# Cross-attention maxima carried in the query stack instead of in separate selection products

## The edit

The two rows of `ka` and `kst` behind the stack of 96 are used. ScalarE, after copying the maxima of a chunk to `maxT`, issues a DMA that writes these 16 rows into rows 96 and 97 of `ka` (one row for even, one for odd heads of each slot; the VectorE reduction writes its maxima in the matching order). Rows 96 and 97 of `kst` are filled once with ones at the keys of the even and the odd head. A weights product then has 98 rows and is the only one per bank; the 16 products with `pick` go. The products of chunk 0's first four banks are issued behind the first two score blocks of chunk 1 instead of ahead of them, and the third score block ahead of the sums. Row 96 of `ka` is later wanted as ones by the self-attention, so its load with ones is issued after all weights products.

```diff
@@ sync
-            sp.wait_ge(fills_made, FILL_ROWS)
-            sp.dma_start(ka[MAX_ROW:MAX_ROW + 1]..., ones[:]).then_inc(ones_in, 16)
             sp.dma_start(w_p0[:], t["w_p0"]).then_inc(wp_in, 16)
...
             stack(1, range(NG), q_high, q_low)
+            sp.wait_ge(fills_made, FILL_ROWS)
+            for c in range(NC):
+                sp.wait_ge(st_full[c], NP)
+            sp.dma_start(ka[MAX_ROW:MAX_ROW + 1]..., ones[:]).then_inc(ones_in, 16)
@@ tensor, weights(c, p)
                 pe.wait_ge(ka_in[c][k], 16 * len(MOVED))
-                nc.tensor.matmul(ps[:, WEIGHT_BANKS[c][p], :], kst[0:MAX_ROW, slot, :],
-                                 ka[0:MAX_ROW, slot, c * CH:(c + 1) * CH], start=True, stop=False)
                 if p == 0:
-                    pe.wait_ge(maxT_ready[c], 1)
-                nc.tensor.matmul(ps[:, WEIGHT_BANKS[c][p], :], pick[:, p, :], maxT[:, c, :], start=False,
+                    pe.wait_ge(max_in[c], 16)
+                nc.tensor.matmul(ps[:, WEIGHT_BANKS[c][p], :], kst[0:MAX_ROW + 2, slot, :],
+                                 ka[0:MAX_ROW + 2, slot, c * CH:(c + 1) * CH], start=True,
                                  stop=True).then_inc(st_full[c], 1)
@@ tensor, order
+            for i in range(2):
+                scores(1, i)
             for p in range(PB):
                 weights(0, p)
-            for i in range(2):
-                scores(1, i)
+            scores(1, 2)
             pe.wait_ge(vbd_ready, 1)
             pe.wait_ge(fills_made, FILL_SUMS)
             sum_weights(0, 0)
             attend(0, 0)
-            scores(1, 2)
             for p in range(PB, PB + 2):
                 weights(0, p)
             scores(1, 3)
@@ vector, maximum(c, i)
-                nc.vector.tensor_reduce(negmax[:, c, i, :],
-                                        ps[:, k:k + 2, :].rearrange("p d (h k) -> p (d h) k", k=LK),
+                nc.vector.tensor_reduce(negmax[:, c, i, :].rearrange("p (e k d) -> p d k e", e=2, d=DB),
+                                        ps[:, k:k + 2, :].rearrange("p d (k e n) -> p d k e n", e=2, n=LK),
                                         AX.X, ALU.max, negate=True).then_inc(max_done[c], 1)
@@ scalar, take_maxima(c)
                 nc.scalar.activation(maxT[0:H, c, :], bank(c, 2)[0:H], ACT.Copy).then_inc(maxT_ready[c], 1)
+                act.wait_ge(maxT_ready[c], 1)
+                act.dma_start(ka[MAX_ROW:MAX_ROW + 2, :, c * CH:(c + 1) * CH].bitcast(F32),
+                              maxT[0:H, c, :].bitcast(F32)).then_inc(max_in[c], 16)
@@ scalar, start
+            nc.scalar.activation(kst[MAX_ROW:MAX_ROW + 2].rearrange("r s (e n) -> r s e n", e=2),
+                                 ident[MAX_ROW:MAX_ROW + 2, MAX_ROW:MAX_ROW + 2]..., ACT.Copy).then_inc(pick_ready, 1)
```

More of the change, by code:

```diff
@@ L183, in build @@
         k_full, k_high, k_low, v_full, v_taken, v_ready = (
-            sems("k_full"), sems("k_high"), sems("k_low"), sems("v_full"), sems("v_taken"), sems("v_ready"))
+            sems("k_full"), sems("k_high"), sems("k_low"), sems("v_full"), sems("v_taken"), sem("v_ready"))
         ka_in, kst_ready = [sems(f"ka_in_{c}", NG) for c in range(NC)], sem("kst_ready")
+        max_in = sems("max_in")
         sq_full, sq_high, sq_low = sem("sq_full"), sem("sq_high"), sem("sq_low")
@@ L285, in stack @@
                                              qkT[g * PAIR:(g + 1) * PAIR, l, :, tokens].bitcast(F32)).then_inc(ka_in[c][g], 16)
-            sp.wait_ge(fills_made, FILL_ROWS)
-            sp.dma_start(ka[MAX_ROW:MAX_ROW + 1].bitcast(F32).rearrange("r a (q n) -> r (a q) n", n=NP * L // P),
-                         ones[:]).then_inc(ones_in, 16)
             sp.dma_start(w_p0[:], t["w_p0"]).then_inc(wp_in, 16)
@@ L296, in _ @@
             stack(1, range(NG), q_high, q_low)
+            sp.wait_ge(fills_made, FILL_ROWS)
+            for c in range(NC):
+                sp.wait_ge(st_full[c], NP)
+            sp.dma_start(ka[MAX_ROW:MAX_ROW + 1].bitcast(F32).rearrange("r a (q n) -> r (a q) n", n=NP * L // P),
+                         ones[:]).then_inc(ones_in, 16)
             stack(0, range(2), k_high, k_low)
@@ L411, in bias_values @@
                     rows = v_grp[:, c * QB + i, :, 0:DH]
-                    nc.gpsimd.tensor_tensor(rows, rows, bias, ALU.add).then_inc(v_ready[c], 1)
+                    nc.gpsimd.tensor_tensor(rows, rows, bias, ALU.add).then_inc(v_ready, 1)
             bias_values(0)
@@ L614, in _ @@
             project(w_q0, 1, 1, q_full[1])
-            pe.wait_ge(pick_ready, 1)
+            pe.wait_ge(pick_ready, 2)
             pe.wait_ge(kst_ready, 1)
+            for i in range(2):
+                scores(1, i)
             for p in range(PB):
                 weights(0, p)
-            for i in range(2):
-                scores(1, i)
+            scores(1, 2)
             pe.wait_ge(vbd_ready, 1)
@@ L796, in _ @@
                     if step == LAG:
-                        for c in range(NC):
-                            pe.wait_ge(v_ready[c], QB)
+                        pe.wait_ge(v_ready, TB)
                     if step >= LAG:
@@ L1333, in _ @@
                                      [P, NP, 2, LK]), ACT.Copy).then_inc(pick_ready, 1)
+            nc.scalar.activation(kst[MAX_ROW:MAX_ROW + 2].rearrange("r s (e n) -> r s e n", e=2),
+                                 ident[MAX_ROW:MAX_ROW + 2, MAX_ROW:MAX_ROW + 2].unsqueeze(1).unsqueeze(3).to_broadcast(
+                                     [2, NP, 2, LK]), ACT.Copy).then_inc(pick_ready, 1)
             take_modulation(0)
```

## What the kernel has to compute

```
x = x + proj(softmax(q k^T / 4) v)      # cross-attention: 1024 tokens of a batch element, 64 context keys, 16 heads of 16
x = x + self_attention(ada_ln(x)); x = x + cross_attention(x, ctx); x = x + ffn(ada_ln(x))
```

## The kernel as it stood

| what | us |
|---|---|
| time, median of 3 runs (lowest, highest) | 189.74 (189.52, 190.85) |
| profiled execution, its own time | 189.99 |
| its span, slowest core (all cores) | 188.0 (185.3 to 188.0) |
| TensorE busy / on the chain that ended last | 176.2 (94%) / 80% |
| ScalarE, VectorE busy | 95.9, 114.3 |
| context load issued by ScalarE's queue, issue to landing | 3.0 |
| load of w_ca, 1,024 KB, issue to landing | 8.7 |

### One profiled run, no edit

One profiled execution on the slowest core, in us unless ns is written; L12 is line 12 of the kernel. 1 busy time (PEld: TensorE's weight loads), 2 busy tenths in 40 slices (PEclk: granted clock), 3 DMA queues, 4 the chain that ended last, 5 costly groups with the idle time before them and its releaser, 6 DMA issues.

```text
span 188.0 us, 3113 instructions; the slowest of 8 cores (185.3 to 188.0 us)
## 1 busy us (share of the span) xinstructions
PE 176.2 (94%) x1187; PEld 114.2 (61%) x1187; DVE 114.3 (61%) x263; ACT 95.9 (51%) x192; POOL 41.4 (22%) x53
## 2 busy tenths in 40 slices
PE   6498899999999999989989999999999999999994
PEld 2154476666777785658655445454344578757994
DVE  2735995355434847987999777787510128294690
ACT  5005594605263134827546997766887623441730
POOL 1310759200000102099601000000400091005000
PEclk9859999999999999999999999999999999999999
DMA  6999876895000000615816910000000000000001
GB/s 93 287 297 317 274 172 143 232 313 129 0 0 3 0 2 0 142 29 134 201 40 197 323 60 0 3 1 0 1 3 0 2 5 0 0 0 3 0 0 56
DMA packets 6734, 16.28 MB, mean 87 GB/s; under 512 B 1248, under 2 KB 1856, under 8 KB 6208
## 3 DMA queue, kind: packets, MB, share of 16 engines
q1 hardware_dynamic: 6352, 13.93, 27.4%
q0 software_dynamic: 288, 2.10, 3.5%
q10 hardware_dynamic: 80, 0.07, 0.1%
HBM read 9.48 MB, written 0.26 MB: 52 GB/s over the span
## 4 chain that ended last, share of the span: by engine, by line
PE 80%; DVE 8%; DMA 6%; ACT 2%; issue 2%; SPq 0%; DVEq 0%; ACTq 0%
PE ps L708 10%; PE ps L718 9%; PE ps L694 7%; PE ps L477 6%; PE ps L489 6%; DMA w_ada<-in_w_ada 4%; PE ps L916 4%; PE ps L554 4%; PE ps L545 4%; PE ps L562 4%; PE ps L926 3%; DVE negmax_half L1136 2%; PE ps L535 2%; PE ps L518 2%; DVE w_q L1208 2%; PE ps L471 2%
## 5 line engine op out<-in xcount | busy, mean ns | idle before, releaser
L1136 DVE TENSOR_REDUCE negmax_half<-ps 128x1 f32<-128x512 f32 x64 | 40.5, 682 | 8.0 <-PE ps L694 7.7
L1411 ACT ACTIVATE probs<-ps 128x512 f32<-128x512 f32 x64 | 34.5, 598 | 13.4 <-PE ps L708 12.9
L694 PE MATMUL ps<-ka,qm 96*128 96x512 f32 x64 | 22.8, 425 | 0.8 <-issue 0.8
L708 PE MATMUL ps<-qm,ka 97*128 97x512 f32 x64 | 23.3, 445 | 0.1
L718 PE MATMUL ps<-probs,w_ada 128*32 128x256 f32 x256 | 20.0, 390 | 0.0
L708 PEld LDWEIGHTS ps<-qm,ka 97*128 97x128 f32 x64 | 9.8, 188 | 12.8 <-ACT probs L1411 10.7
L323 POOL TENSOR_TENSOR rstd<-spread,minus_half 128x4 f32<-128x4 f32 (+1 forms) x6 | 5.2, 867 | 54.5 <-DVE spread L969 39.6
L694 PEld LDWEIGHTS ps<-ka,qm 96*128 96x128 f32 x64 | 12.0, 189 | 6.4 <-DVE negmax_half L1136 2.7
L1277 ACT ACTIVATE probs<-ps 128x512 f32<-128x512 f32 x16 | 8.5, 598 | 13.2 <-PE ps L510 13.2
L987 DVE TENSOR_REDUCE negmax<-ps 128x16 f32<-128x1024 f32 x8 | 9.7, 1222 | 6.4 <-PE ps L489 6.1
L489 PE MATMUL ps<-kbd,qkT 128*128 128x512 f32 x48 | 12.1, 398 | 1.4 <-DVE qkT L979 1.4
(11 more groups left out here) (168 smaller groups left out, 320.5 us busy)
## 6 DMA issues: line engine op xcount, KB each, us to landing
ka<-qkT SPq DMA_DIRECT2D x48, 128.0 KB, 2.4
w_ada<-in_w_ada SPq DMA_DIRECT2D x4, 512.0 KB, 8.3
x_tok<-in_x SPq DMA_DIRECT2D x2, 512.0 KB, 8.2
w_sa<-in_w_sa SPq DMA_DIRECT2D x1, 1024.0 KB, 14.5
w_ca<-in_w_ca SPq DMA_DIRECT2D x1, 1024.0 KB, 8.7
xT<-in_w POOLq DMA_DIRECT2D x1, 1024.0 KB, 8.2
xh<-in_w POOLq DMA_DIRECT2D x1, 1024.0 KB, 12.3
bc<-in_bc SPq DMA_DIRECT2D x1, 768.0 KB, 12.9
```

Source lines behind the costliest of these rows:

```text
L694: nc.tensor.matmul(job_bank(("scores", u)), qm[0:MAX_ROW, g, hp, s, i * P:(i + 1) * P], ka[0:MAX_ROW, 2 * g + s, h * CH:(h + 1) * CH], sta ...
L708: nc.tensor.matmul(ps[:, T_BANKS[u % len(T_BANKS)], :].rearrange("p (e n) -> p e n", e=2), ka[0:MAX_ROW + 1, 2 * g + s, kb * P:(kb + 1) * ...
L1136: nc.vector.tensor_reduce(negmax_half[:, h, g, n:n + 1], job_bank(("scores", u)), AX.X, ALU.max, negate=True).then_inc(sa_job_taken, 1)
L1411: nc.scalar.activation(to, ps[:, T_BANKS[u % len(T_BANKS)], :], ACT.Exp, scale=SCALE).then_inc(sa_exp_done, 1)
```

## Expected

The prediction took TensorE to bound the chain from 34 to 64 us: 3.7 us of products removed, about 1.85 + 1.5 + 0.4 us of waits added, net near 0, a little added for a slower DMA: 189.9 us, range 188.7 to 191.3.

## Timing with the edit

Run time went up by 3.9%.

The changed kernel takes 197.66 us (median of 4 runs, 196.86 to 198.82) against 189.98 us of the kernel before: a ratio of 1.039, 95% interval 1.035 to 1.043. The forecast was 189.9 us, 188.7 to 191.3. They leave out runs in which the cores of one die were slowed, so a ratio can differ a little from the quotient of two medians.

The account below looks back on a forecast made before the run.

Parts of the forecast that it names:

- The 16 selection products are 3.7 us on the path: TensorE's chain from 34 to 64 us: 16 products of 0.24 us each, 3.7 us, nearly all expected to be given back.
- 1.9 less 0.3 for later exponentials: Chunk 1: eight products fewer give back 1.9 us; the sums wait about 0.3 us more for exponentials that start later.
- The first DMA lands by 38.8 us even at the worst 5.2 us: Chunk 0's maxima: DMA issued near 33.6 us, landed by 38.8 us, before TensorE asks for it at 38.9 us.
- The second DMA needs at least 2.3 us and TensorE waits 1.2 us: Chunk 1's maxima: DMA lands at about 52.5 us; TensorE, ready at 50.98 us before, waits 1.2 us.
- The new order leaves TensorE idle for 1.65 us, and chunk 0 ends 0.4 us later: Chunk 0: TensorE idles for the low query parts; six products (1.4 us) go, 1.85 us of idle time comes.
- The strongest way to the other side: Chunk 0's DMA meets w_ada and w_ca loads, 7 us; chunk 1's takes 3 us; about 192 us. Slower by over 1%: 0.13.

## Afterwards

### Why the prediction was wrong

The forecast was no change, 189.9 us; measured was 197.66 us, 3.9% slower. The main cause is the DMA that brings the maxima into the query stack: with it taken out and everything else of the change kept, the kernel takes 190.12 us, 0.995 times the kernel before. The largest part of the loss comes from that DMA's meeting the weight loads. When these 1.5 MB are held back until the first such DMA has landed, the time falls to 193.89 us (1.011 times before); when TensorE's idle stretches are filled with unread products as well, to 191.92 us (1.007). With the loads in the way the DMA landed late and the granted clock fell on more cores; the runs show both, and do not price them apart.

Point by point, as the prediction put it:

- **The 16 selection products are 3.7 us on the path, and nearly all is given back.** This step failed. Their number and size were right, their worth was not. Only 14 of the 16 stood on the chain of the kernel before, 3.3 us together; the other two ran while the chain was on VectorE's reduction. And with no DMA and the old order, where of TensorE's work only the products are gone, the time from the first copy of the maxima to the query products of the self-attention falls from 36.5 to 35.1 us: 1.4 us, not 3.7. The products had covered other waits. Without them TensorE stands idle 0.73 us for the low query parts in the first chunk, and in the second the projection waits for VectorE's normalised output and the sums for an exponential, so eight products fewer in the second chunk return 1.0 us where the prediction counted 1.9 less 0.3 for later exponentials.
- **The first DMA lands by 38.8 us even at the worst 5.2 us. This step failed, and the largest part of the loss hangs on it.** The 5.2 us was the longest landing of other transfers. This one was issued 1.6 to 2.7 us behind the second of two loads, 1.5 MB together, with the DMA engines 93% busy, and took 6.2, 6.6, 6.7 and 8.0 us on the four cores that waited for it, 0.6 to 0.9 us each; with fillers in TensorE's idle stretches and the same loads it took up to 9.2 us, and the wait was 3.6 us. With the loads held back it landed in 3.0 us and no core waited. The kernel before had a row that pointed this way: another 32 KB DMA within the core, issued among the first loads (on their own queue), took 12.8 us to land, and 2.7 us when it alone was moved behind the weights products. By the Trainium skill, "DMA: Bandwidth & Descriptors", section "Issuing engines are not separate DMA queues", transfers from different engines end on the same 16 DMA engines and interleave. By that rule a second issuing engine gives no way round a bulk load, and the trace agrees: 6.66 us at a DMA share of 0.93, 3.02 us at 0.03.
- **The second DMA needs at least 2.3 us and TensorE waits 1.2 us.** It took 2.9 to 3.0 us on all eight cores, with the DMA engines idle, and TensorE waited 1.9 to 2.0 us. This term was taken from the minimum of larger transfers (128 KB, where the maxima are 32 KB); the wait was mis-sized by 0.7 to 0.8 us.
- **The new order leaves TensorE idle for 1.65 us, and chunk 0 ends 0.4 us later.** The mechanism was right, and so was the idle time: 1.66 us without the maxima's DMA. With it TensorE was idle 1.80 to 1.94 us, because the issue held ScalarE for 1.07 to 1.21 us ahead of the copy from which the low query parts are made; the prediction put that at nothing. The time from the first to the second copy of the maxima came out 0.7 us longer than before without the DMA, and 0.8 to 1.1 us longer with one that nobody had to wait for. The new order alone costs 1.1 us (17.0 against 15.9 us).
- **The granted clock was not thought of.** TensorE's idle time went up, and on six of eight cores the clock fell to 1.2 GHz for some microseconds behind the wait for the second DMA: on the slowest core the same 8 projection products took 3.24 us where they took 1.73, and from the second copy of the maxima to the query products of the self-attention these six took 22.2 to 22.7 us where the cores at full clock needed 20.9 to 21.0. On one core it also fell behind the wait for the low query parts, where 12 score products took 4.59 us instead of 3.00. Repeated runs agree: the lowest mean clock of a core was 0.965 to 0.973 in the four runs of the changed kernel, 0.982 to 0.991 in the ten without the DMA, and 0.980 to 0.991 in the ten with the loads held back and the idle stretches filled. The Trainium skill, "TensorE: Matmul & The Clock Gate", section "What's actually happening", describes the clock as gated by how busy TensorE has been recently. The trace agrees with that: 0.63 granted right after a stretch in which TensorE was busy for 5.00 of 8.10 us, and with unread products in the second wait the stretch behind it took 20.9 to 21.0 us on all eight cores.
- **Slowest of eight.** The time is that of the slowest core. Before, the time from the first copy of the maxima to the query products of the self-attention was 36.4 to 36.6 us on all cores; a wait on a contended DMA and a clock that falls on some cores made it 38.0 to 42.4 us. The prediction worked with one core's numbers.
- **The strongest way to the other side** was the collision of the first DMA with the loads, with 7 us for it, 3 us for the second and 192 us in total. Both landing times came so (6.2 to 8.0 and 2.9 to 3.0 us). The total was 5.7 us short, as the clock and the lower worth of the products were not in it.

The term by term account, in ratios to the kernel before: products gone alone 0.990; with the new order 0.995; with two uncontended DMAs and a steady clock 1.007; with a clock that can fall 1.011; with the loads in the way 1.039. The intervals of the first two overlap, and so do those of 1.007 and 1.011; these steps rest on the times between the marks on the single cores. The last step is clear of noise. It contains the contended landing and the falls of clock that it brings on, which were not told apart. In the profiled execution 2.6 us of the slowest core's time are a later start of its first copy of the maxima (35.6 us, where the latest before was 33.0). Cores started late too with the load of ones moved alone (34.4 us), without the maxima's DMA (34.5 us) and with the loads held back (35.0 us), and whether the change makes such starts likelier was not settled.

### What to carry to other kernels

Before a DMA is put between two engines' steps, look at what else the DMA engines do at that very moment: a landing time read in a quiet stretch says nothing beside a bulk load, and bulk loads that nobody needs yet can wait for the small transfer. Work that is taken from the busiest engine is worth only what it does not cover: take it out by itself first, and read which wait appears in its place. On several cores a new wait is paid at its worst, and with the clock that it costs behind it.

### What the runs showed of the hardware

- A DMA of 16 rows of 2 KB into 2 partitions, within the core, took 2.9 to 3.0 us from issue to landing on idle DMA engines, 6.2 to 9.2 us while 1.5 MB of loads moved at 265 to 305 GB/s. ScalarE's queue was held 1.1 to 1.2 us by the issue of the first one, and 0.6 us by that of the second. The load on the DMA engines does not explain this: with the big loads held back, at a DMA share of 0.07, the first issue still took 1.1 to 1.2 us. The cause is open.
- The clock fell on some cores and not on others of the same run with the same program and the same idle time: TensorE waited 1.9 to 2.0 us for the second DMA on all eight, and cores 2 and 7 kept 1.00 throughout. With the loads held back the idle time was the same, and the clock fell behind it on one core. A fall also followed idle time that was no wait for a DMA (0.65 on core 2 with the loads held back, behind the wait for the low query parts). Once down, the clock stayed at 0.50 for 6.1 us on one core although TensorE was busy throughout.
